# Reordering the work around the expert search of an attention, retention and mixture-of-experts kernel

### What is the reference?

```python
h = tok_attention(x)                      # 64 x 49 = 3136 tokens of 128
h = h + retention(layernorm(h))
xf = layernorm(h)                         # 3136 x 128
probs = softmax(xf @ gate_w)              # 16 experts
scores, tok_idx = top_k(probs.T, 196)     # each expert picks its 196 best tokens
toks = xf[tok_idx]
y = (gelu(toks @ w1 + b1) @ w2 + b2) * scores[..., None]   # hidden size 512
routed = zeros_like(xf).at[tok_idx.reshape(-1)].add(y.reshape(-1, 128))
shared = gelu(xf @ sw1 + sb1) @ sw2 + sb2
return h + routed + shared
```

### Which lines change?

All of it is order; no instruction's size changes, and the count of products is the same.

- The four hidden products of shared group 0 move from the head of the search to the end of the retention loop: two ahead of the last group's transposes, two behind its logits.
- The search still has three shared pieces to a step. Behind it two pieces, not eight, stand ahead of the offset products; then four; the rest behind the slots' transposes.
- On GpSimd the residual sums of the last two groups move behind the gathers of the first four experts, of which the fourth now comes before the wait for the stored groups.
- On TensorE the second list product moves ahead of the first expert, the second slot picking ahead of the second expert, and the first expert's output ahead of the second's hidden product. The later outputs move ahead likewise.

```diff
--- before.py
+++ after.py
@@ -408,7 +408,7 @@
                     nc.gpsimd.tensor_tensor(out_g[p][:], out_g[p][:], h_all[:, ds(TG * g, TG), :], ALU.add).then_inc(out_ready, 1)
 
                 pool.wait_ge(sb2_added, NG)
-                with pool.Fori(0, NG // 2) as j:
+                with pool.Fori(0, NG // 2 - 1) as j:
                     for p in range(2):
                         add_residual(2 * j + p, p)
 
@@ -430,12 +430,14 @@
                                                      in_=y[e % RING][s][:], in_offset=None, compute_op=ALU.add).then_inc(scattered, 16)
 
                 pool.wait_ge(table_out, 16)
-                for e in range(RING - 1):
+                for e in range(RING):
                     gather(e)
+                for p in range(2):
+                    add_residual(NG - 2 + p, p)
                 for p in range(2):
                     pool.wait_ge(out_sent[p], 16 * NG // 2)
                 for e in range(E):
-                    if e + RING - 1 < E:
+                    if e >= 1 and e + RING - 1 < E:
                         gather(e + RING - 1)
                     scatter(e)
 
@@ -1325,6 +1327,24 @@
                         ins = nc.tensor.matmul(bank[2][0:T2, u * E:(u + 1) * E], hn_t[:, GT * g + u * T2:GT * g + (u + 1) * T2], gate_w[:], start=True, stop=True)
                     ins.then_inc(lg_ready, 1)
 
+                def shared_hidden(g, c):
+                    if g >= 1:
+                        pe.wait_ge(sh_gelu, HC * (g - 1) + c + 1)
+                    else:
+                        pe.wait_ge((h2_done, var_taken, lg_done, hnt_copied)[c], NG)
+                    nc.tensor.matmul(bank[c][:, 0:GT], sw1[:, c * 128:(c + 1) * 128], hn_t[:, GT * g:GT * (g + 1)], start=True, stop=True).then_inc(sh_ready, 1)
+
+                def shared_output(g, u):
+                    if u == 0:
+                        pe.wait_ge(sh_gelu, HC * g + HC)
+                        if g >= 2:
+                            pe.wait_ge(shy_taken, g - 1)
+                    for c in range(HC):
+                        ins = nc.tensor.matmul(bank[5 + 2 * (g % 2)][0:T2, u * D:(u + 1) * D], hid[g % 2][:, c, u * T2:(u + 1) * T2], sw2[:, c, :],
+                                               start=(c == 0), stop=(c == HC - 1))
+                    if u == TG - 1:
+                        ins.then_inc(shy_ready, 1)
+
                 for i in range(-1, NG + 2):
                     ahead, here, back, last = i + 1 < NG, 0 <= i < NG, 0 <= i - 1 < NG, 0 <= i - 2 < NG
                     if here:
@@ -1346,6 +1366,9 @@
                         out_projection(i - 1)
                     if here:
                         values(i, 1)
+                    if i == NG + 1:
+                        shared_hidden(0, 0)
+                        shared_hidden(0, 1)
                     if last:
                         turn_hn(i - 2)
                     if ahead:
@@ -1357,6 +1380,8 @@
                     if last:
                         logits(i - 2)
 
+                shared_hidden(0, 2)
+                shared_hidden(0, 3)
                 pe.wait_ge(pr_ready, 2)
                 for j in range(TG):
                     ins = nc.tensor.transpose(bank[4][:, j * T2:(j + 1) * T2],
@@ -1368,27 +1393,9 @@
                     pe.wait_ge(cnt_ready, q + 1)
                     nc.tensor.matmul(bank[6][:, 0:4], same_expert[:], cnt[:], start=True, stop=True).then_inc(tot_ready, 1)
 
-                def shared_hidden(g, c):
-                    if g >= 1:
-                        pe.wait_ge(sh_gelu, HC * (g - 1) + c + 1)
-                    nc.tensor.matmul(bank[c][:, 0:GT], sw1[:, c * 128:(c + 1) * 128], hn_t[:, GT * g:GT * (g + 1)], start=True, stop=True).then_inc(sh_ready, 1)
-
-                def shared_output(g, u):
-                    if u == 0:
-                        pe.wait_ge(sh_gelu, HC * g + HC)
-                        if g >= 2:
-                            pe.wait_ge(shy_taken, g - 1)
-                    for c in range(HC):
-                        ins = nc.tensor.matmul(bank[5 + 2 * (g % 2)][0:T2, u * D:(u + 1) * D], hid[g % 2][:, c, u * T2:(u + 1) * T2], sw2[:, c, :],
-                                               start=(c == 0), stop=(c == HC - 1))
-                    if u == TG - 1:
-                        ins.then_inc(shy_ready, 1)
-
                 def shared_piece(k):
-                    g, m = (k - HC) // (2 * TG), (k - HC) % (2 * TG)
-                    if k < HC:
-                        shared_hidden(0, k)
-                    elif g == NG - 1:
+                    g, m = k // (2 * TG), k % (2 * TG)
+                    if g == NG - 1:
                         shared_output(g, m)
                     elif m % 2 == 0:
                         shared_hidden(g + 1, m // 2)
@@ -1399,7 +1406,7 @@
                     for k in range(lo, hi):
                         shared_piece(k)
 
-                S1, S2, S3, S4 = PIECES * STEPS, PIECES * STEPS + 8, PIECES * STEPS + 12, 2 * HC * NG
+                S1, S2, S3, S4 = PIECES * STEPS, PIECES * STEPS + 2, PIECES * STEPS + 6, 2 * HC * NG - HC
 
                 pe.wait_ge(xp_ready, 1)
                 for q in range(STEPS):
@@ -1469,17 +1476,17 @@
                                                    start=(c == 0), stop=(c == HC - 1))
                     ins.then_inc(ey_ready, 1)
 
+                list_product(1)
                 turn_tok(0, 0)
                 hidden(0, 0, first=True)
-                list_product(1)
+                pick_slots(1)
                 turn_tok(1, 1)
+                output(0, 0, first=True)
                 hidden(1, 1)
-                pick_slots(1)
                 turn_tok(2, 2)
-                output(0, 0, first=True)
+                output(1, 1)
                 hidden(2, 2)
                 turn_tok(3, 3)
-                output(1, 1)
                 with pe.Fori(1, E // RING) as j:
                     for p in range(RING):
                         e = RING * j + p
```

### What does the profiler show before the change?

One profiled execution on the slowest core, in us unless ns is written; L12 is line 12 of the kernel. 1 busy time (PEld: TensorE's weight loads), 2 busy tenths in 40 slices (PEclk: granted clock), 3 DMA queues, 4 the chain that ended last, 5 costly groups with the idle time before them and its releaser, 6 DMA issues.

```text
span 829.6 us, 22108 instructions
## 1 busy us (share of the span) xinstructions
PE 719.4 (87%) x7494; PEld 593.8 (72%) x7494; DVE 467.0 (56%) x1867; ACT 361.2 (44%) x1103; POOL 270.5 (33%) x457
## 2 busy tenths in 40 slices
PE   5999999999999999999999967989856995676671
PEld 5978888888888888888888744666644775676561
DVE  6575757576666676666666654575545869011110
ACT  0355555555555555555554425564413331132220
POOL 2133333333332323232323200231311114377774
PEclk9999999999999999999999979797956998688986
DMA  8511100010001010101010000000004201055531
GB/s 215 119 33 25 26 24 25 24 25 24 25 18 31 16 33 16 33 16 33 16 26 23 8 1 2 3 4 2 3 0 139 85 26 31 25 139 119 126 78 17
DMA packets 45323, 33.86 MB, mean 41 GB/s; under 512 B 23744, under 2 KB 39535, under 8 KB 45277
## 3 DMA queue, kind: packets, MB, share of 16 engines
q1 hardware_dynamic: 40156, 29.80, 13.5%
q0 software_dynamic: 5120, 3.42, 3.0%
HBM read 28.18 MB, written 5.02 MB: 40 GB/s over the span
## 4 chain that ended last, share of the span: by engine, by line
PE 72%; DVE 11%; POOL 5%; DMA 4%; issue 4%; ACT 3%; SPq 0%; POOLq 0%; DVEq 0%
PE psum L1106 16%; PE psum L1082 13%; PE psum L1097 8%; PE psum L1113 5%; PE psum L1122 5%; PE psum L1069 3%; POOL out_dram L429 3%; PE psum L1055 3%; DMA out_dram<-y,idx_all 2%; PE psum L1457 2%; PE psum L1382 2%; PE psum L1468 2%; PE psum L1374 2%; PE psum L1283 1%; PE psum L1307 1%
## 5 line engine op out<-in xcount | busy, mean ns | idle before, releaser
L373 POOL TENSOR_SCALAR probs<-probs,p_rec 118x196 f32<-118x196 f32 (+1 forms) x320 | 133.3, 429 | 326.0 <-DVE p_rec L735 326.0
L455 ACT ACTIVATE probs<-probs,neg_max 118x196 f32<-118x196 f32 (+1 forms) x320 | 143.5, 449 | 83.3 <-DVE neg_max L711 83.3
L1106 PE MATMUL psum<-p_t,x_n 98*97 98x294 f32 x512 | 141.7, 419 | 2.8 <-issue 1.7
L1082 PE MATMUL psum<-x_t,g_t 97*118 97x196 f32 (+1 forms) x640 | 123.7, 333 | 0.0
L721 DVE COPY p_t<-psum 98x472 f32<-98x472 f32 (+1 forms) x192 | 102.4, 561 | 30.1 <-PE psum L1097 28.2
L711 DVE CUSTOM_DVE_ANT_0 probs<-psum,bias_neg 118x196 f32<-118x196 f32 (+1 forms) x320 | 100.0, 358 | 34.3 <-PE psum L1082 33.5
L1106 PEld LDWEIGHTS psum<-p_t,x_n 98*97 98x97 f32 x512 | 81.9, 165 | 43.3 <-issue 10.3
L1082 PEld LDWEIGHTS psum<-x_t,g_t 97*118 97x118 f32 (+1 forms) x640 | 102.9, 183 | 0.1
L1097 PE MATMUL psum<-ident,probs 118*98 118x118 f32 (+1 forms) x640 | 87.5, 267 | 9.0 <-DVE p_t L721 8.6
L467 ACT COPY px_t<-psum 97x294 f32<-97x294 f32 x128 | 52.2, 408 | 80.1 <-PE psum L1106 75.8
L1097 PEld LDWEIGHTS psum<-ident,probs 118*98 118x98 f32 (+1 forms) x640 | 68.4, 128 | 22.3 <-issue 10.0
(11 more groups left out here) (207 smaller groups left out, 1057.4 us busy)
## 6 DMA issues: line engine op xcount, KB each, us to landing
w<-in_w_dram SPq DMA_DIRECT2D x32, 256.0 KB
x_t<-in_x_t_dram SPq DMA_DIRECT2D x32, 147.0 KB, 2.2
x_n<-in_x_dram SPq DMA_DIRECT2D x32, 147.0 KB
idx_b<-in_idx_dram SPq DMA_DIRECT2D x7, 525.2 KB
prob_rows<-rows SPq DMA_DIRECT2D x1, 1764.0 KB
out_dram<-out_g SPq DMA_DIRECT2D x8, 196.0 KB
x_s<-in_x_s_dram SPq DMA_DIRECT2D x32, 36.8 KB, 1.7
b<-in_b_dram SPq DMA_DIRECT2D x16, 49.0 KB
```

Of the source, the lines that this page charges most:

```text
L373: ins = nc.gpsimd.tensor_scalar(probs[0:m, kp, c, :], probs[0:m, kp, c, :], p_rec[0:m, kp, c:c + 1], 0.0, ALU.mult, ALU.add)
L455: nc.scalar.activation(probs[0:m, kp, c, :], probs[0:m, kp, c, :], ACT.Exp, bias=neg_max[0:m, kp, c:c + 1], scale=-1.0, accum_out=p_sum[0: ...
L1082: ins = nc.tensor.matmul(s_bank[c // 2][0:m, (c % 2) * N:(c % 2 + 1) * N], g_t[:, b, c * CR:c * CR + m], x_t[p][:, b * N:(b + 1) * N], sta ...
L1106: ins = nc.tensor.matmul(banks[a][0:CA, 0:6 * NQ], x_n[p][:, 2 * b + s, :], p_t[:, s, a * 6 * NQ:(a + 1) * 6 * NQ], start=(s == 0), stop=( ...
```

### How fast was the old version?

| what | before |
|---|---|
| median of 3 runs | 831.52 us (830.76 to 831.57) |
| the profiled execution's own time | 831.37 us |
| its span | 829.6 us |
| mean granted TensorE clock | 0.918 |
| PE / DVE / ACT / POOL busy | 719.4 / 467.0 / 361.2 / 270.5 us |
| POOL instructions of L429 (scatters) | 32, 49.5 us, mean 1547 ns |

### What was expected?

The prediction took a serial chain around the search, then GpSimd's scatters, to bound the kernel. The first scatter's 10.7 us gain, less 0.2 to 0.5 us of costs, gave 821.0 us, between 818.0 and 824.5 us.

### Faster or slower?

The edit saved 1.0% of the run time.

| | before | after |
|---|---|---|
| median | 831.14 us (829.4 to 832.13, 6 runs) | 823.16 us (819.96 to 825.02, 6 runs) |
| the profiled execution's own time | 831.37 us | 823.53 us |
| its span | 829.6 us | 821.7 us |
| mean granted TensorE clock | 0.918 | 0.921 |
| PE / DVE / ACT / POOL busy | 719.4 / 467.0 / 361.2 / 270.5 us | 719.5 / 466.7 / 360.0 / 264.8 us |

The ratio of the times is 0.9899 (0.9878 to 0.9921): the kernel became 1.0% faster, by 8.0 us between the medians and 8.4 us by the ratio. TensorE's busy time is the same within 0.1 us, as a change of order should have it; on TensorE only the waits differ.

The account below looks back on a forecast made before the run.

Parts of the forecast that it names:

- The first expert: From first indices to first scatter: list product starts early, second hidden product leaves the path; first scatter 716.3 against 727.01 us.
- GpSimd's new order costs nothing there: GpSimd at the first scatter: the forecast listed no cost for moving gathers and sums; first scatter at about 716.3 us.
- The scatters pass the gain on: GpSimd after the first scatter: busy throughout, scatters every 6.35 us or so, so the first scatter's gain reaches the end.
- Offset products ahead of most of the shared pieces: Slots after the search: with two shared pieces ahead instead of eight, VectorE's 3.56 us wait goes; 4.0 us saved.
- Late residual sums: VectorE's list work: the last two sums, moved behind the gathers, stop slowing its two `part` copies; 2.9 us saved.
- The first list product takes back about 2 us: TensorE before the first indices: this 5.1 us product can't start before the last shared output, so VectorE waits for it.
- First indices 4.9 us earlier: End of VectorE's list work: 4.0 us from slots and 2.9 us from sums, less about 2 us for the list product.
- The early hidden products fill idle time: TensorE ahead of the search: the hidden products moved there mostly fill idle time, so they cost little.
- The rest: The whole sum, start of search to first scatter: 10.7 us gained, less 0.2 to 0.5 us of costs.

Follow-up runs that it names:

- the latest one: The changed kernel with the offset products put back behind eight shared pieces, early hidden products kept early: 834.75 us, beside 832.18 us for the kernel before.

### Why was the prediction right, and which of its steps missed?

The forecast was 821.0 us, between 818.0 and 824.5; measured were 823.16 us, from 831.14. The main cause of the gain is TensorE's order around the first experts. Undoing that order alone in the changed kernel brought the time back to 829.02 us, where the kernel before took 832.6 us in the same batch, and the first scatter followed the first token indices by 23.23 us in place of 17.98. Done alone on the kernel before, it brought 832.6 to 828.36 us and that stretch from 23.74 to 17.86 us. The smaller part is that the first indices come 2.89 us earlier, and there the forecast was off by 2 us.

- *The first expert, 5.8 us from the first indices to the first scatter.* Right: 17.98 us, from 23.74. The second expert's hidden product no longer stands ahead of the first output, and the second list product starts 2.1 us behind the first indices, where it had stood behind the first hidden product. Inside the sum there were misses that cancelled. The forecast has `y` 16.0 us behind its first indices and the scatter 1.9 us behind `y`; measured were 17.0 us and some 0.95 us. The second list product took 7.2 us (704.29 to 711.48 us), because TensorE's issue paused twice in it, 1.67 and 1.63 us; the only length that the forecast has for a list product is 5.1 us. The first expert's tokens were transposed only when it ended. And the store of the late groups was taken as what the first scatter waits for. It was not: the scatter went 0.95 us behind `y`, and just as far behind it with the two sums put back, where the last stores were issued over 20 us earlier.
- *GpSimd's new order costs nothing there.* Missed by 0.6 us: the first scatter starts 0.95 or 0.96 us behind the end of `y` in all six traces with GpSimd's new order (all four first gathers ahead of the wait for the stored groups), and 0.31 us in the two traces with the old one (726.70 to 727.01 us in the kernel before). Why is not shown.
- *The scatters pass the gain on.* Right. GpSimd issues the same 32 scatters and as many gathers in the same order, at some 6.3 us for each expert, in both kernels. From first to last scatter it took 94.49 us, from 95.49; the six other traces lie between 94.96 and 96.20, so 1 us is no more than such traces differ by.
- *Offset products ahead of most of the shared pieces, 4.0 us.* The mechanism was right and the size too large: the slots came 2.45 us earlier (51.46 us behind the start of the search, from 53.91). VectorE's wait of 3.56 us went, but the search took 0.61 us longer with two more output pieces in it (foreseen as 0.2 to 0.5), and `sel<-run`, VectorE's step ahead of the slots, took 1.62 us in place of 0.57. That last was not foreseen: since VectorE reaches it earlier, it now meets the residual sum of group 5 on GpSimd, which ran from 682.66 to 683.92 us. In all three traces with early offsets where that sum starts just ahead of `sel`, `sel` takes 1.62 us; in the one where it starts behind it (the four hidden products put back at the head of the search, `sel` at 680.76 us, the sum at 684.37 us), 0.57 us.
- *Late residual sums, 2.9 us of VectorE's time.* Right for the two copies of the slots' digits, which fell from 1.74 and 1.88 us to 0.29 each, but 1.1 us of it was given back at once: the cast behind the copies took 0.92 us in place of 0.43, and the 13 comparisons behind the cast 2.44 us in place of 1.85. They now ran beside the first list product (see the last section). So from the slots to its meeting with that product VectorE gained 1.95 us, not 2.9. With the sums put back alone, the first indices came only 0.37 us later and the time was 824.03 us, not to be told from 823.16.
- *The first list product takes back about 2 us.* Right in kind and nearly in size: VectorE waited 1.51 us for it. This product needs both VectorE's operand and the copy of the last shared output. In the kernel before, the copy ended at 692.95 us and the operand came last, at 693.68; in the changed kernel the operand was there at 693.02 us and the copy ended at 693.82.
- *First indices 4.9 us earlier.* This is the step that failed most: 2.89 us. The sum was 4.0 and 2.9 less 2; measured were 2.45 and 1.95 less 1.51. Seen from TensorE, the first list product started 1.74 us earlier (61.32 to 59.58 us behind the start of the search) and took 0.15 us less, and VectorE, which in the kernel before came to its end 1.04 us late, is there in time.
- *The early hidden products fill idle time.* Right: the last out projection ahead of them started 1.78 us later than before (615.07 and 616.85 us) and the search 1.79 us, so they delayed nothing.
- *The rest.* The forecast has 10.7 less 0.2 to 0.5 us from the start of the search to the first scatter; measured were 8.65 (94.51 to 85.86 us). That is 1.7 us short. The profiled execution of after also reached the search 1.79 us later, with a granted clock of 0.79 in place of 0.87 from 460 to 500 us, and its scatters took 1.0 us less. Together that is the 2.5 us between the forecast and the profiled execution (1.7 and 1.8 less 1.0). As far as the runs show, the later start and the shorter run of the scatters are not of the change; that the second took 1.0 us off the miss is luck.

What a page says of the slowed `sel`: the Trainium skill, page "SBUF — State Buffer", section "SBUF: two separate sides", states that VectorE and GpSimd share a port pair under an exclusive lock, and that a VectorE instruction with two SBUF inputs and a GpSimd instruction that reads SBUF block each other for the whole instruction. The trace agrees: `sel` is issued at 682.73 us, the sum on GpSimd ends at 683.92 us, and 0.57 us of undisturbed work behind that end gives 684.49 us, within 0.15 us of its end at 684.35.

Not settled: how much of the 1.74 us by which the first list product starts earlier belongs to the offsets and how much to the early hidden products. Each was undone alone in one run only, and the pauses of the list products differ by up to 2 us between traces, which is as large as the parts.

### What carries over to other kernels?

Where a chain of equal steps ends the kernel, find what starts the chain, and put nothing ahead of it on any engine that isn't needed for it. Here that was one hidden product ahead of the first output, and a list product that could start while the first tokens were still being fetched; together they were worth some 5 of the 8 us. A wait that is removed from one engine is worth only what the second longest path to the next meeting point leaves: ask when the other engine arrives there before adding up the terms, and what the instructions that move will now run beside. And lay two traces over each other at the start of the changed stretch, since the code ahead of it can shift by more than the term in question.

### What did the runs show of the hardware?

**VectorE was slower beside the list products.** The cast (98x512, int32 to f16) took 0.43 us in every trace, for either half of the slots, where neither a residual sum nor the issue of a list product ran beside it. Beside the first list product, with GpSimd idle, it took 0.92 us in the changed kernel, 1.09 us in that kernel with TensorE's old order, and 0.53 and 0.50 us in two other traces. With TensorE's new order alone it fell almost wholly into a pause of the list product (700.50 to 700.93 us, the pause up to 700.80) and took 0.43 us. The two go together in the eight traces; no run isolated the cause.

**The same code ahead of the change took different times.** In eight profiles the search began between 631.13 and 638.95 us, though nothing ahead of it was changed but, in some, four hidden products that stand in idle time of TensorE. The granted clock goes with part of it: from 460 to 500 us it was 0.87 in the trace that began the search at 631.13, 0.79 in that of the changed kernel (634.29), and 0.76 in the latest one. But with TensorE's new order around the first experts alone it was 0.87 there and the search began at 634.97 us; from 500 to 600 us the clock was then 0.84, where the kernel before had 0.86. The six executions of the changed kernel lie within 5.1 us of each other.

**TensorE's issue pauses in the list products.** They are 256 small matmuls with a weight load each. In the trace of the changed kernel, the second one is in three parts, of 121, 128 and 7 matmuls. The first two start at 704.29 and 707.72 us; TensorE's timeline from 704 us has the third:

```profile
711.18 0.30 PE L1437 MATMUL psum<-hot_b,hot_a 98*13 98x16 f16 x7 [1.63 <-issue]
```

The pauses stand 128 matmuls apart, which with their loads is 256 instructions. With TensorE's new order alone in the kernel before, the first list product paused 1.93 us after 126 matmuls and 1.77 us after 128 more; with that order undone in the changed kernel, 0.86 and 2.40 us at the same places. In the first list product of the kernel before and of the changed kernel only the second of these pauses stands (1.82 and 1.55 us, behind 254 matmuls). The profile shows no operand awaited. The Trainium skill, page "Runtime: NRT & Kernel Launch", section "Instruction fetch mechanics", states that engines refill their instructions in blocks of 256, at a cost that is mostly hidden. The spacing agrees with the blocks; that the cost is hidden does not agree with pauses of 1.6 us, if the pauses are such refills. No run isolated that, so the cause is open.
